# Value and output projections as three rounded products of 512 columns, with context blocks and logits in other places of the tile

**Profiler page.** One profiled execution on the slowest core, in us unless ns is written; L12 is line 12 of the kernel. 1 busy time (PEld: TensorE's weight loads), 2 busy tenths in 40 slices (PEclk: granted clock), 3 DMA queues, 4 the chain that ended last, 5 costly groups with the idle time before them and its releaser, 6 DMA issues.

```text
span 628.2 us, 13891 instructions
## 1 busy us (share of the span) xinstructions
PE 563.3 (90%) x4734; PEld 486.8 (77%) x4735; DVE 408.2 (65%) x817; ACT 292.8 (47%) x487; POOL 256.0 (41%) x211
## 2 busy tenths in 40 slices
PE   4799999999999985049999999999999999999972
PEld 3586876868778574049999999999999999999961
DVE  2435566668666665857778657856887678875631
ACT  1332423333333221136766655846677576674510
POOL 5000012123021322351667475655665655765342
PEclk9999999999999998559999999999999999999987
DMA  9901230303201001655997999779888799887452
GB/s 244 276 11 35 87 120 3 121 18 103 88 31 52 2 35 38 181 167 146 240 258 183 222 225 255 177 182 250 236 202 225 173 256 255 206 223 177 96 128 27
DMA packets 94961, 93.54 MB, mean 149 GB/s; under 512 B 30590, under 2 KB 64382, under 8 KB 94929
## 3 DMA queue, kind: packets, MB, share of 16 engines
q1 hardware_dynamic: 81232, 76.26, 42.3%
q0 software_dynamic: 13696, 16.85, 14.2%
HBM read 85.66 MB, written 18.40 MB: 166 GB/s over the span
## 4 chain that ended last, share of the span: by engine, by line
PE 77%; DMA 5%; DVE 5%; issue 4%; ACT 4%; POOL 2%; SPq 1%; ACTq 0%; DVEq 0%; POOLq 0%
PE bank L947 12%; PE bank L909 11%; PE bank L742 9%; PE tpair L684 6%; PE bank L711 6%; PE bank L921 5%; PE pair L921 5%; PE pair L909 5%; PE bank L772 4%; PE bank L725 2%; PE tpair L883 2%; PE bank L734 2%; PE pair L761 2%; PE bank L791 1%; DMA probs_buf<-in_L_attn_w_o_dram 1%
## 5 line engine op out<-in xcount | busy, mean ns | idle before, releaser
L609 POOL DMA_INDIRECT out_dram<-ctx_sb,back x64 | 129.8, 2028 | 111.3 <-issue 52.3
L596 POOL DMA_INDIRECT ctx_sb<-xn_scratch,idx x64 | 69.3, 1083 | 34.0 <-issue 25.8
L519 POOL TENSOR_TENSOR rstd<-vare,neghalf 128x1 f32<-128x1 f32 x24 | 13.4, 560 | 159.1 <-DVE vare L1186 158.8
L909 PE MATMUL bank<-xT_hi,gu_hi 128*128 128x208 f32 x256 | 72.9, 285 | 2.6 <-DVE probs_buf L1442 2.6
L909 PE MATMUL bank<-xT_hi,gu_lo 128*128 128x208 f32 x256 | 70.6, 276 | 0.0
L909 PE MATMUL bank<-xT_lo,gu_hi 128*128 128x208 f32 x256 | 70.6, 276 | 0.0
L570 POOL DMA_INDIRECT list_scratch<-entry,slot x32 | 32.9, 1028 | 49.7 <-issue 23.3
L909 PEld LDWEIGHTS bank<-xT_hi,gu_hi 128*128 128x128 f32 x256 | 49.9, 195 | 3.3 <-DVE probs_buf L1442 2.6
L883 PE MATMUL tpair<-ident,ctx_sb 128*128 128x128 f32 x128 | 32.9, 319 | 20.0 <-DMA ctx_sb<-xn_scratch,idx 20.0
L909 PEld LDWEIGHTS bank<-xT_lo,gu_hi 128*128 128x128 f32 x256 | 49.6, 194 | 0.0
L909 PEld LDWEIGHTS bank<-xT_hi,gu_lo 128*128 128x128 f32 x256 | 49.6, 194 | 0.0
(11 more groups left out here) (226 smaller groups left out, 1571.9 us busy)
## 6 DMA issues: line engine op xcount, KB each, us to landing
wvT<-in_L_ffn_Wd_dram SPq DMA_DIRECT2D x33, 256.0 KB, 4.8
wvT<-in_L_ffn_Wd_dram SPq DMA_DIRECT2D x66, 128.0 KB, 5.7
ctx_sb<-in_ctx_dram SPq DMA_DIRECT2D x8, 1024.0 KB, 5.2
wqT<-in_L_ffn_Wg_dram SPq DMA_DIRECT2D x17, 384.0 KB, 3.8
wqT<-in_L_ffn_Wu_dram SPq DMA_DIRECT2D x17, 384.0 KB, 4.2
wkT<-in_L_ffn_Wg_dram SPq DMA_DIRECT2D x16, 384.0 KB
wkT<-in_L_ffn_Wu_dram SPq DMA_DIRECT2D x16, 384.0 KB
woT<-in_L_ffn_cWg_dram SPq DMA_DIRECT2D x17, 256.0 KB, 4.8
```

Of the source, the lines that this page charges most:

```text
L596: return nc.gpsimd.indirect_dma_start(dst, None, xn_dram, bass.IndirectOffsetOnAxis(ap=at, axis=0), bounds_check=B * S - 1, oob_is_err=False)
L609: return nc.gpsimd.indirect_dma_start(of, bass.IndirectOffsetOnAxis(ap=at, axis=0), src, None, bounds_check=B * S - 1, oob_is_err=False, c ...
L909: last = nc.tensor.matmul(dst, lhsT(pw, c), xT[px][:, c, x.par, :], start=(c == 0 and n == 0), stop=(c == NC - 1 and n == 2))
```

**Timings so far.**

| | before |
|---|---|
| median of 3 runs (lowest, highest) | 630.1 us (628.65, 635.03) |
| profiled execution, its own time | 630.23 us |
| its span in the trace | 628.2 us |
| mean granted TensorE clock | 0.965 |
| TensorE matmul busy | 563.3 us (90%) |
| VectorE, ScalarE, GpSimd busy | 408.2, 292.8, 256.0 us |
| 140 to 160 us: TensorE, VectorE, ScalarE busy | 19.99, 14.59, 8.12 of 20 us |

**Reference program.**

```python
x = x + xattn(layernorm(x), ctx, mask)              # x (16, 64, 512), ctx (16, 256, 512)
x = x + attn(layernorm(x), w_q, w_k, w_v, w_o)
x = x + moe(layernorm(x), gate_w, Wg, Wu, Wd, cWg, cWu, cWd)   # 32 experts, top 4, two sizes

def attn(x, w_q, w_k, w_v, w_o):                    # 16 heads of 32
    proj = lambda w: einsum('bsd,ed->bse', x, w).reshape(b, s, 16, 32).transpose(0, 2, 1, 3)
    q, k, v = proj(w_q), proj(w_k), proj(w_v)
    probs = softmax(einsum('bhqd,bhkd->bhqk', q, k) / sqrt(32))
    a = einsum('bhqk,bhkd->bhqd', probs, v).transpose(0, 2, 1, 3).reshape(b, s, 512)
    return einsum('bsd,ed->bse', a, w_o)

logits = layernorm(x) @ gate_w.T                    # gate of the routed part, (1024, 32)
```

**Patch.** The values and the output projection, each four float32 products of 512 columns (the values in sixteen of 256 columns and 64 output rows), become twelve F32R products of 512 columns with all 128 output rows. For them ScalarE writes the `hi` part and VectorE the `lo` part of the second norm and of the attention output in every tile, and of both weights in the first tile; they lie in buffers that the expert stage uses later. The values now stand in PSUM by batch, and ScalarE puts them in place with four copies for one. Two of the four transposed context blocks are made one tile earlier, among the transposed probabilities, one moves ahead of the query projection, and one stays. The logits move from before attention to behind the output projection, their maximum and exponentials into the next tile, and the cross exponential goes ahead of the copy of the second half of the probabilities. Behind the last tile the third norm goes ahead of the lists' rows.

```diff
         cgu = [[sb(f"cgu_{part}{n}", [P, 2, NC, CI], F32R) for part in ("hi", "lo")] for n in range(2)]
         cdn = [[sb(f"cdn_{part}{n}", [P, D], F32R) for part in ("hi", "lo")] for n in range(2)]
         xT = [sb(f"xT_{part}", [P, NC, 2, CAP], F32R) for part in ("hi", "lo")]
+        wv_parts = [[dn[c // 2][part][:, c % 2, :] for c in range(NC)] for part in range(2)]
+        wo_parts = [[cgu[c // 2][part][:, c % 2, :, :].rearrange("p a b -> p (a b)") for c in range(NC)]
+                    for part in range(2)]
+        xn2_parts = [t[:, :, :, :].rearrange("p a b c -> p (a b c)")[:, 0:D].rearrange("p (c n) -> p c n", c=NC)
+                     for t in xT]
+        attn_parts = [t[:, :, :, :].rearrange("p a b c -> p (a b c)")[:, D:2 * D].rearrange("p (c n) -> p c n", c=NC)
+                      for t in xT]
         aT = [[sb(f"aT_{part}{n}", [P, 2, 2 * P], F32R) for part in ("hi", "lo")] for n in range(2)]
         aTc = [[sb(f"aTc_{part}{n}", [P, 2, 2 * P], F32R) for part in ("hi", "lo")] for n in range(2)]
         xg = [ctx_sb[:, n, 0:2, :] for n in range(2)]
...
-            "first": "xn2T ctx0 ctx1 ctx2 ctx3 xn1T pT0 pT1 xpT",
-            "loop": "xn2T ctx0 ctx1 xn3T ctx2 ctx3 xn1T pT0 pT1 xpT",
+            "first": "xn2T ctx0 ctx1 ctx2 ctx3 xn1T next0 pT0 next1 pT1 xpT",
+            "loop": "xn2T ctx2 xn3T ctx3 xn1T next0 pT0 next1 pT1 xpT",
+            "prelast": "xn2T ctx2 xn3T ctx3 xn1T pT0 pT1 xpT",
             "last": "xn2T xn3T pT0 pT1",
...
                     fill(t, f"ctx{dc}", mode, lambda b: [
                         (b[:, c * P:(c + 1) * P], ctx_sb[:, y.par, c, dc * P:(dc + 1) * P], P) for c in range(MC)])
+            def turn_next(t, n, mode, dc):
+
+                fill(t, f"next{dc}", mode, lambda b: [
+                    (b[:, c * P:(c + 1) * P], ctx_sb[:, n.par, c, dc * P:(dc + 1) * P], P) for c in range(MC)])
+
             def turn(src, n=NC):
                 return lambda b: [(b[:, c * P:(c + 1) * P], src[:, c * P:(c + 1) * P], P) for c in range(n)]
             def mm4(dst, lhsT, rhs):
                 for c in range(NC):
                     last = nc.tensor.matmul(dst, lhsT[:, c, :], rhs[:, c, :], start=(c == 0), stop=(c == NC - 1))
+                return last
+
+            def mm4_parts(dst, lhsT, rhs):
+
+                for c in range(NC):
+                    for n, (px, pw) in enumerate(((0, 0), (1, 0), (0, 1))):
+                        last = nc.tensor.matmul(dst, lhsT[px][:, c, :], rhs[pw][c], start=(c == 0 and n == 0),
+                                                stop=(c == NC - 1 and n == 2))
                 return last
             def ctx_here(y):
...
             def values():
-                for b in range(BT):
-                    for dc in range(NC):
-                        for hh in range(2):
-                            w = wT["wv"][:, dc, :].rearrange("p (g two n) -> p two g n", two=2, n=P)[:, hh]
-                            last = nc.tensor.matmul(vl[hh * S:(hh + 1) * S, b * 2 * P:(b + 1) * 2 * P],
-                                                    xn2T[:, dc, b * S:(b + 1) * S], w,
-                                                    start=(dc == 0), stop=(dc == NC - 1))
-                last.then_inc(sig["v_done"], 1)
+                mm4_parts(vl[:, :], xn2_parts, wv_parts).then_inc(sig["v_done"], 1)
             def turn_probs(x, mode, j):
                 fill(x.t, f"pT{j}", mode, lambda b: [
...
                 fill(t, "xn2T", mode, turn(xn2), (sig["ln2_done"], t + 1 + CREDIT))
                 if mode != "last":
                     ctx_here(y)
-                    turn_ctx(t, y, mode, 0, 1)
+                    if mode == "first":
+                        turn_ctx(t, y, mode, 0, 1)
+                    turn_ctx(t, y, mode, 2)
                 wait_copied(pe, t, "xn2T", mode)
                 pe.wait_ge(sig["attnT_done"], t + CREDIT)
                 project("wq", qo, "q_done")
                 if mode != "first":
                     fill(t, "xn3T", mode, turn(xn3[:, z.par, :]), (sig["ln3_done"], t + CREDIT))
-                if mode != "last":
-                    turn_ctx(t, y, mode, 2)
                 pe.wait_ge(sig["x2_done"], t + CREDIT)
                 project("wk", ko, "k_done")
                 if w is not None:
...
                     fill(t, "xn1T", mode, turn(xn1), (sig["ln1_done"], y.t + 1 + CREDIT))
                 self_scores(x)
                 pe.wait_ge(sig["slot_done"], t - 1 + CREDIT)
+                pe.wait_ge(sig["xn2lo_done"], t + 1 + CREDIT)
+                pe.wait_ge(w_split["wv"], 2)
                 values()
                 if mode != "last":
                     cross_scores(t, y, mode)
+                if mode in ("first", "loop"):
+                    ctx_here(y.ahead(1))
+                    turn_next(t, y.ahead(1), mode, 0)
                 turn_probs(x, mode, 0)
+                if mode in ("first", "loop"):
+                    turn_next(t, y.ahead(1), mode, 1)
+                if mode == "last":
+                    logits(t, z, mode)
                 turn_probs(x, mode, 1)
-                if mode != "first":
-                    logits(t, z, mode)
                 pe.wait_ge(sig["vsb_done"], t + 1 + CREDIT)
                 attention(x, mode, 0)
...
                 if mode != "last":
                     readout(t, y, mode)
                 pe.wait_ge(sig["attnT_done"], t + 1 + CREDIT)
-                mm4(ko[:, :], attnT, wT["wo"]).then_inc(sig["o_done"], 1)
+                pe.wait_ge(w_split["wo"], 2)
+                mm4_parts(ko[:, :], attn_parts, wo_parts).then_inc(sig["o_done"], 1)
+                if mode in ("loop", "prelast"):
+                    logits(t, z, mode)
             tiles(pe, step)
             end = Tile(T // 2 - 1, 1)
...
                 nc.scalar.activation(enl[:, :], floored[:, :], ACT.Exp, scale=-1.0)
                 nc.scalar.activation(el[:, :], logit[:, :], ACT.Exp, bias=lmax[:, :]).then_inc(sig["lexp_done"], 1)
+            def split_hi(name, parts):
+
+                for dc in range(NC):
+                    wait_copied(act, 0, f"{name}{dc}", "cross")
+                for c in range(NC):
+                    last = copy(parts[0][c], wT[name][:, c, :])
+                last.then_inc(w_split[name], 1)
+
+            def cp_next(t, n, mode, dc):
+                cp(t, f"next{dc}", mode, chunks(ctxT[:, dc, :], P), (sig["xs_done"], n.t + CREDIT))
+
             def body(x, mode):
-                t, y, z = x.t, x.ahead(1), x.ahead(-1)
+                t, y, z, w = x.t, x.ahead(1), x.ahead(-1), x.ahead(-2)
                 cp(t, "xn2T", mode, xn2T[:, :, :], (sig["v_done"], t + CREDIT))
-                if mode != "last":
+                if mode == "first":
                     cp_ctx(t, y, mode, 0)
                     cp_ctx(t, y, mode, 1)
+                if mode != "last":
+                    cp_ctx(t, y, mode, 2)
+                wait_copied(act, t, "xn2T", mode)
+                copy(xn2_parts[0], xn2T[:, :, :]).then_inc(sig["xn2hi_done"], 1)
+                if w is not None:
+                    gate_exp(w)
+                if mode == "first":
+                    split_hi("wv", wv_parts)
                 act.wait_ge(sig["q_done"], t + 1 + CREDIT)
                 act.wait_ge(sig["ss1_done"], t + CREDIT)
                 copy(qT[:, :, :], chunks(qo[:, :], P)).then_inc(sig["qT_done"], 1)
                 if mode != "first":
                     cp(t, "xn3T", mode, xn3T[:, :, :], (sig["logit_done"], t - 1 + CREDIT))
-                if mode != "last":
-                    cp_ctx(t, y, mode, 2)
+                if mode == "first":
+                    split_hi("wo", wo_parts)
                 act.wait_ge(sig["k_done"], t + 1 + CREDIT)
                 act.wait_ge(sig["ss1_done"], t + CREDIT)
                 copy(kT[:, :, :], chunks(ko[:, :], P)).then_inc(sig["kT_done"], 1)
...
                                          scale=SS_SCALE).then_inc(sig[f"sexp{a}_done"], 1)
                 act.wait_ge(sig["v_done"], t + 1 + CREDIT)
                 act.wait_ge(sig["av_done"], t + CREDIT)
-                copy(v_sb[:, :], vl[:, :]).then_inc(sig["vsb_done"], 1)
+                for hh in range(2):
+                    for b in range(BT):
+                        last = copy(chunks(v_sb[hh * S:(hh + 1) * S, b * 2 * P:(b + 1) * 2 * P], P),
+                                    vl[b * S:(b + 1) * S, :].rearrange("p (g two n) -> p two g n", two=2, n=P)[:, hh])
+                last.then_inc(sig["vsb_done"], 1)
+                if mode in ("first", "loop"):
+                    cp_next(t, y.ahead(1), mode, 0)
                 cp(t, "pT0", mode, pT[:, 0:4, :], (sig["av_done"], t + CREDIT))
+                if mode in ("first", "loop"):
+                    cp_next(t, y.ahead(1), mode, 1)
+                if mode != "last":
+                    cross_exp(y.t)
                 cp(t, "pT1", mode, pT[:, 4:8, :], (sig["av_done"], t + CREDIT))
                 if mode != "last":
```

(46 more changed lines are left out.)

**Forecast.** TensorE was taken to bound the tiles: 2.2 us saved a tile, less 0.3 to 0.5 us idle, net about 1.75 us over eight tiles, 14 us, less about 1 us for weight splitting: 13 us, so 617 us, range 612.5 to 623.

**Effect.** Run time stayed within half a per cent, up by 0.47%.

The change made the kernel slightly slower: a median of 634.4 us (630.92 to 637.51, 12 runs) against 630.45 us (627.79 to 635.03, 12 runs), a ratio of 1.0047 on record with a 95% interval of 1.0026 to 1.0068 (the two medians alone give 1.0063). Forecast was 617 us.

A forecast was written before the change was run, and what follows sets the result against it.

The forecast's parts named there:

- TensorE bounds this stage: In the tile shown, the chain that ended last runs almost wholly on TensorE, 26.7 us between query projections.
- 0.3 to 0.5 us of idle time a tile: Mid-tile, attention waits for the second probabilities' copy, now behind the cross exponential; TensorE idles 0.3 to 0.5 us.
- each projection gives back about 1.1 us, 2.2 us a tile: Values (3.60 us) and output projection (3.63 us) become twelve rounded products each, taking 2.3 to 2.6 us.
- The price of 0.19 us: Time per rounded 512-column product, from the expert stage's down products: 12% of 628.2 us; estimate may be low.
- so nothing is lost there: Behind the output projection, logits help cover the second norm: 2.5 + 0.8 us, as 3.63 us did before.
- Context blocks and logits keep their work: In the tile, the moved context blocks and logits were taken to need the same work as before; no saving counted.
- less about 1 us for splitting the weights in the first tile: In the first tile, splitting the weights costs about 1 us once, taken off the 14 us gain.
- The strongest way to the other side: Late VectorE and ScalarE's four value copies add 2 us a tile, about 632 us; no separate chance, within 1% had 0.07.

**Why the prediction of 617 us was wrong.**

The main cause of the outcome: the tile was bound by two chains of nearly the same length, and the products shortened only one. With the rounded products alone, every block in its old place, a tile took 26.75 us against 26.76 us before, although TensorE had 3.37 us less work in four tiles; its idle time grew by 3.40 us. That the other chain runs through the softmax on VectorE was shown by a cut there: 0.47 us taken off each of two reductions brought the tile with the products to 26.16 us, and the float32 kernel, where TensorE is the longer chain, only to 26.71 us. That it also runs through the second norm is read from TensorE's wait of 0.49 us for it; no run shortened the norm. The change as a whole gave 0.24 us a tile, 2.1 us in seven tiles.

That was lost again outside of them. The closing order alone delays the first list scatter by 1.3 us, and with only that order put back the kernel was at 0.9989 of before instead of 1.0047, about 3.7 us. What is beyond the 1.3 us goes, in part at least, with TensorE's granted clock. That was lower on the mean over the executions of the kernel after (0.957) than over those of the kernel before (0.962): the two of twelve executions that were granted 0.962 took 630.9 and 632.5 us, the three at 0.954 took 634.7 to 637.5 us. At 0.960 to 0.962 the kernel before took 631.7 to 632.1 us on the mean (nine executions in each of two series), so at the same clock the two kernels are nearly equal. Whether the change brings the lower clock about was not tested.

Forecast was a gain of 13 us, and the medians moved by 4 us the other way. By hand, over eight tiles: 6.9 us of the 17 us between are the price of the products (1.34 us a tile in place of 2.2), 5.2 us are waiting and cover (1.34 - 0.24 = 1.10 us a tile in place of 0.45), and the last 5 us lie outside the tiles or in the last one.

Point by point, as the prediction put it:

- "TensorE bounds this stage": true of the kernel before, and no help. TensorE was busy for 105.97 of 107.00 us in four tiles, but busy at 99% says nothing of how far the next chain is. It could be read from the same rows: the second softmax half ended 5.60 us after the values' start, and values, cross scores and the first probabilities' transposes took 3.60 + 1.73 + 0.53 = 5.86 us. There were 0.3 us of room in a place where 1.1 us was to be saved. This is the step that failed first: the prediction saw the softmax's end at 156.90 us and charged only 0.3 to 0.5 us of idle time a tile, where the products alone gave back the whole 1.34 us, and the whole change gave back 1.10 us. The Trainium skill, in Perfetto Trace Analysis, section Identifying the Most-Contended Engine, says to optimize the most-contended engine first, and warns that matmul busy time is not a good measure of how close a kernel is to the roofline. Here TensorE was that engine in the tiles by its busy time, and its relief alone gave 0.01 us a tile; the warning is on another question, which no run here tests.
- "each projection gives back about 1.1 us, 2.2 us a tile": mis-sized, the second step that failed. Twelve products took 2.94 and 2.95 us, not 2.3 to 2.6, so each gave 0.66 or 0.68 us, 1.34 us a tile. The price of 0.19 us came from a share of the chain over a count of instructions, and the chain held only part of them. The timeline of the kernel before has the down products 0.23 us apart (0.229 us on the mean from 331.73 to 334.94 us). In the Trainium skill, TensorE: Matmul & The Clock Gate, section Back-to-back issue gap, an isolated product of 512 columns has a gap of about 216 ns at the full clock; these come 229 ns apart with a weight load each, and the start and end of a group add to it.
- That the logits behind the output projection still cover the second norm, "so nothing is lost there": right. With the logits put back ahead of attention the tile was 0.31 us longer, since the 2.95 us of the output projection no longer cover the second norm; in that run, and in the one with the products alone, TensorE waited 0.49 us for it.
- "Context blocks and logits keep their work": their work, not their cover. Ahead of the query projection one block always hid under the copy of the transposed norm; among the probabilities the two blocks go through the same two PSUM buffers as the probabilities and wait for ScalarE (0.31 us). In all, about 0.9 us of new waiting stands between the cross scores and the readout, of which 0.31 us is for ScalarE's copy of a context block and 0.15 us for the cross exponential. Put back alone the context blocks made the tile 0.18 us shorter; TensorE then waited 0.42 us for the softmax in their place. With float32 products all the new places together cost 0.95 us a tile (27.71 against 26.76 us); with the rounded ones they save 0.23 us (26.75 to 26.52), since among them the logits' place covers the norm.
- "less about 1 us for splitting the weights in the first tile": not seen. VectorE ended the splitting 0.26 us before the first scores arrived, and the first tile took 26.12 us after, 26.51 us before.
- The closing order was not costed. With the third norm ahead of the rows of the lists, VectorE waits for GpSimd's power and applies the norm before it computes the slots that release the first scatter: 5.53 us from the last residual to that scatter against 4.22 us. By hand that is 1.3 us; put back alone, it moved the run by 3.7 us, with a higher granted clock besides. Between the profiled executions of these two kernels 2.17 us more lie in the last tile and 2.06 us ahead of the first scores, where the code is the same and the clock was lower in the kernel after. That the weights of expert 2 collide with the gathered rows was tried and was not it (with the load held back 4.0 us further behind the first gather the run stayed within 0.2%).
- The strongest way to the other side, 2 us a tile through a late VectorE and the copies of the values, did not happen: ScalarE had finished the four copies 0.5 us before its next work, and none of the seven tiles got longer. The time it named, 632 us, was near by luck, for another reason.

Open: the products alone were 0.7% slower than before with tiles, close and first scatter all as before (186, 14.6 and 4.2 us). In the one profile the difference lies in 1.65 us of gathering and 3.1 us of the experts, whose code is the same, and these stages scatter by as much between other kernels. Its mean granted clock was 0.957 too. Open as well: no run made the softmax or the norm shorter in the kernel after itself, so what that would gain there is not known.

**What to carry to other kernels.**

Before an engine is made lighter, measure in the same rows by how much each wait along its tile was missed: where the next chain is 0.3 us behind, 0.3 us is paid, and the rest of the saving goes idle. Where two chains are equal, cut both or move the freed engine's work to where it now waits, and price the cover that the moved work gave in its old place. A reordering behind the loop is part of the change: ask for each line of it what the next transfer is waiting for. And before a small difference of two kernels is explained, compare the clock that each was granted.

**What was not expected of the hardware.**

TensorE's clock fell in the last tile in six of the seven profiled kernels with rounded products, and in none of the three with float32 ones, up to its residual. In the kernel after it was at full rate (2.4 GHz) through the self scores, and then mostly at half (1.2 GHz) while the values ran, with the engine busy throughout; the twelve products took 4.55 us there:

```profile
228.11:230.11 2.00, 2.00 (x66) 1.89 (x67) 1.17 (x5) 0.00 (x0) 0.25 (x1) 1.00 0.00 0
230.11:234.11 4.00, 4.00 (x12) 3.09 (x11) 3.86 (x8) 1.26 (x2) 3.08 (x4) 0.57 0.02 1
```

The kernel after with the closing order back has the same code up to there and kept the full rate:

```profile
226.18:228.18 2.00, 2.00 (x66) 1.89 (x67) 1.17 (x5) 0.00 (x0) 0.25 (x1) 1.00 0.00 0
228.18:232.18 4.00, 2.69 (x13) 1.92 (x11) 3.86 (x8) 2.28 (x6) 3.09 (x4) 1.00 0.02 1
```

From the last self scores to the last residual these two executions took 16.33 and 14.16 us. With float32 values the same stretch took 13.70 to 14.64 us. A third execution with the same code up to there, that of the kernel with the load held back, took 17.31 us, also at the lower clock. So a part of the outcome, 2 to 3 us, comes and goes with the clock of that tile; what decides it wasn't tried.
